# All six PV chunks between the two transposes, scores one step later

## The edit

All six `pv` chunks of a sequence stand together between `x1` and `x3`, with `turn` in their middle, one step later than before. `st` and `exp`, and all stages behind them, come one step later against `mx`; `st(b, 5)` stands at the start of the step after `st(b, 0)` to `st(b, 4)`. The lists of SyncE, GpSimd, ScalarE, VectorE and TensorE are put in another order. `QS`, `KS` and `VB` get a fifth buffer, which VectorE also fills at the start; `part1` to `part3` stay at four. The uses of `RING` for `QS`, `KS` and `VB` and of 2 for `Y` become `SLOTS` and `HELD`; these renamed uses are left out of the diff here. The loops run one or two steps longer.

```diff
@@ -27,6 +27,8 @@
 RING = 4
+SLOTS = 5
+HELD = 2
@@ -109,14 +111,14 @@
-        QS = [sb(f"QS{i}", [128, NH, S], BF16) for i in range(RING)]
-        KS = [sb(f"KS{i}", [128, NKV, KLEN], BF16) for i in range(RING)]
-        VB = [sb(f"VB{i}", [128, NB * NLO * 2, 2 * HD], F32) for i in range(RING)]
+        QS = [sb(f"QS{i}", [128, NH, S], BF16) for i in range(SLOTS)]
+        KS = [sb(f"KS{i}", [128, NKV, KLEN], BF16) for i in range(SLOTS)]
+        VB = [sb(f"VB{i}", [128, NB * NLO * 2, 2 * HD], F32) for i in range(SLOTS)]
...
             def step(t):
                 load_x(t)
-                spread_rec(t - 5)
-                send_max(t - 3)
+                spread_rec(t - 6)
                 q_rows(t - 1, 1, 1)
                 q_rows(t - 1, 1, 5)
                 k_rows(t - 1, 2)
                 q_rows(t - 1, 2, 0)
-                store_x(t - 21)
-                send_den(t - 4)
+                send_max(t - 3)
+                store_x(t - 22)
+                send_den(t - 5)
                 rows_free(t)
                 q_rows(t, 0, 2)
                 q_rows(t, 0, 3)
                 q_rows(t, 0, 4)
-                store_rec(t - 4)
                 k_rows(t, 0)
+                store_rec(t - 5)
                 k_rows(t, 1)
-            for t in range(B + 21):
+            for t in range(B + 22):
...
             def step(t):
+                low_max(t - 6)
                 inverse(t, 0)
-                divide(t - 8)
+                add_normed(t - 10, A2, s_a2, s_x1)
+                divide(t - 9)
+                inverse(t - 12, 3)
+                add_normed(t - 13, F2, s_f2, s_fin)
                 remainder(t - 3)
-                inverse(t - 9, 2)
-                add_normed(t - 12, F2, s_f2, s_fin)
-                low_max(t - 5)
-                inverse(t - 8, 1)
+                inverse(t - 10, 2)
                 third(t - 3)
-                inverse(t - 10, 3)
-                add_normed(t - 8, A2, s_a2, s_x1)
-
-            for t in range(B + 12):
+                inverse(t - 9, 1)
+            for t in range(B + 13):
...
             def step(t):
+                exp(t - 5, 5)
                 take_xn1(t)
-                exp(t - 4, 5)
+                norm(t - 7, 1, A1, A2, s_a2, s_x1)
+                take_turned(t - 3)
+                take_y(t - 5)
+                take_xn3(t - 8)
+                exp(t - 4, 0)
                 take_qk(t)
-                take_y(t - 4)
-                take_xn3(t - 7)
                 first_part(t)
-                exp(t - 3, 0)
+                exp(t - 4, 1)
                 take_v(t)
-                exp(t - 3, 1)
-                exp(t - 3, 2)
-                norm(t - 8, 3, F1, F2, s_f2, s_fin)
+                exp(t - 4, 2)
+                norm(t - 9, 3, F1, F2, s_f2, s_fin)
+                exp(t - 4, 3)
                 second_part(t)
-                exp(t - 3, 3)
-                exp(t - 3, 4)
-                take_turned(t - 2)
-                norm(t - 5, 1, A1, A2, s_a2, s_x1)
-
-            for t in range(B + 8):
+                exp(t - 4, 4)
+            for t in range(B + 9):
...
             def step(t):
+                take_f(t - 13)
+                maxima(t - 6, 1)
                 maxima(t - 6, 2)
-                norm_x1(t - 11)
+                norm_x1(t - 12)
+                spread_f(t - 13)
+                norm_x(t - 2)
+                spread_x(t)
+                moments(t - 13, 3)
+                moments(t, 0)
                 maxima(t - 6, 3)
                 maxima(t - 6, 4)
-                spread_x1(t - 10)
+                spread_x1(t - 11)
                 maxima(t - 6, 5)
                 maxima(t - 6, 6)
                 maxima(t - 6, 7)
-                moments(t - 10, 2)
+                moments(t - 11, 2)
+                invert_den(t - 9)
                 maxima(t - 6, 8)
+                take_a(t - 10)
                 maxima(t - 6, 9)
-                invert_den(t - 8)
-                take_a(t - 9)
+                spread_a(t - 10)
                 maxima(t - 6, 10)
-                spread_a(t - 9)
                 high_max(t - 6)
-                moments(t - 9, 1)
-                take_f(t - 11)
-                spread_x(t)
-                spread_f(t - 11)
-                moments(t, 0)
+                moments(t - 10, 1)
                 maxima(t - 5, 0)
-                maxima(t - 5, 1)
-                norm_x(t - 1)
-                moments(t - 11, 3)
...
             maxima(0, 0)
-            maxima(0, 1)
             moments(5, 0)
             fill(1)
-            norm_x(4)
             ternary()
             step(6)
             fill(2)
             step(7)
             fill(3)
-            for t in range(8, B + 11):
+            step(8)
+            fill(4)
+            for t in range(9, B + 13):
...
             def step(t):
-                ff(t - 8)
+                ff(t - 9)
                 mx(t - 2, 1)
-                pv(t - 4, 0)
+                st(t - 5, 5)
+                mx(t - 2, 2)
+                x1(t)
+                pv(t - 5, 0)
+                pv(t - 5, 1)
+                pv(t - 5, 2)
                 turn(t - 3)
-                pv(t - 4, 1)
-                pv(t - 4, 2)
-                pv(t - 4, 3)
-                x1(t)
-                mx(t - 2, 2)
-                st(t - 4, 5)
+                pv(t - 5, 3)
+                pv(t - 5, 4)
+                pv(t - 5, 5)
+                x3(t - 8)
+                st(t - 4, 0)
                 mx(t - 2, 3)
                 qk(t)
                 mx(t - 2, 4)
-                pv(t - 4, 4)
-                pv(t - 4, 5)
-                x3(t - 7)
                 mx(t - 2, 5)
-                st(t - 3, 0)
+                st(t - 4, 1)
                 mx(t - 2, 6)
                 v(t)
                 mx(t - 2, 7)
-                st(t - 3, 1)
+                st(t - 4, 2)
                 mx(t - 2, 8)
-                st(t - 3, 2)
+                op(t - 6)
+                st(t - 4, 3)
                 mx(t - 2, 9)
-                op(t - 5)
                 mx(t - 2, 10)
-                st(t - 3, 3)
                 mx(t - 1, 0)
-                st(t - 3, 4)
+                st(t - 4, 4)
             warm(WARM)
             pe.wait_ge(s_early, EARLY)
@@ -983,7 +990,7 @@
             v(1)
             constants()
             mx(0, 0)
-            for t in range(2, B + 8):
+            for t in range(2, B + 9):
```

More of the change, by code:

```diff
@@ L118, in build @@
         PT = [sb(f"PT{i}", [128, 1024], F32) for i in range(TILES)]
-        Y = [sb(f"Y_{i}", [128, NLO, S], F32) for i in range(2)]
+        Y = [sb(f"Y_{i}", [128, NLO, S], F32) for i in range(HELD)]
         den = [sb(f"den_{i}", [128, NLO * S // 16], F32) for i in range(2)]
@@ L202, in build @@
         s_fin = sem("s_fin")
-        EARLY, VCONST, MCONST, LATE, NEG = 16 * 5, 16 * 2, 16 * 2, 16 * 6, 16 * RING
+        EARLY, VCONST, MCONST, LATE, NEG = 16 * 5, 16 * 2, 16 * 2, 16 * 6, 16 * SLOTS
         STACK = 16 * 9
@@ L255, in rows_free @@
                 if on(b):
-                    free(sp, b, s_st_ps, CHUNKS, RING)
+                    free(sp, b, s_st_ps, CHUNKS, SLOTS)
             def q_rows(b, part, c):
@@ L265, in q_rows @@
                     r = BL + HD * c
-                    sp.dma_start(QS[i][r:r + HD, :, :], src[:, 0, :]).then_inc(s_stack[i], 16)
+                    sp.dma_start(QS[b % SLOTS][r:r + HD, :, :], src[:, 0, :]).then_inc(s_stack[i], 16)
             def k_rows(b, part):
@@ L275, in k_rows @@
                     r = BL + HD * c
-                    sp.dma_start(KS[i][r:r + HD * n].rearrange("r h s -> r (h s)"),
+                    sp.dma_start(KS[b % SLOTS][r:r + HD * n].rearrange("r h s -> r (h s)"),
                                  src[0:32 * n, 1, :].unsqueeze(1).broadcast_to([32 * n, COPIES, S]))\
@@ L283, in send_max @@
                     sp.wait_ge(s_mt, b + 1)
-                    sp.dma_start(QS[b % RING][MAXROW:MAXROW + 2, :, :], MpT[:]).then_inc(s_mrow, 16)
+                    sp.dma_start(QS[b % SLOTS][MAXROW:MAXROW + 2, :, :], MpT[:]).then_inc(s_mrow, 16)
             def send_den(b):
@@ L291, in send_den @@
                     free(sp, b, s_rec, bufs=2)
-                    sp.dma_start(den[i][:], Y[i][HD:128:2 * HD].rearrange("r a s -> r (a s)")).then_inc(s_den[i], 16)
+                    sp.dma_start(den[i][:], Y[b % HELD][HD:128:2 * HD].rearrange("r a s -> r (a s)")).then_inc(s_den[i], 16)
             def store_rec(b):
@@ L391, in divide @@
                     free(gp, b, s_op_ps, bufs=2)
-                    gp.tensor_tensor(yn[i][:], Y[i][:], rden[i][:], ALU.mult).then_inc(s_yn, 1)
+                    gp.tensor_tensor(yn[i][:], Y[b % HELD][:], rden[i][:], ALU.mult).then_inc(s_yn, 1)
             def low_max(b):
@@ L453, in take_y @@
                     act.wait_ge(s_pv, CHUNKS * b + CHUNKS)
-                    free(act, b, s_yn, bufs=2)
-                    nc.scalar.copy(Y[b % 2][:], ps_y[:]).then_inc(s_y, 1)
```

(20 more changed lines are left out.)

## What the kernel has to compute

```python
def attn(x, W_qkv, b_qkv, W_out, b_out):        # x: (32, 256, 128)
    q, k, v = jnp.split(x @ W_qkv + b_qkv, [128, 160], axis=-1)
    ...
    scores = jnp.einsum('bkgsd,bktd->bkgst', q, k) / np.sqrt(8)
    scores = jnp.where(causal, scores, -jnp.inf)
    y = jnp.einsum('bkgst,bktd->bkgsd', jax.nn.softmax(scores, axis=-1), v)
    ...
    return y @ W_out + b_out

x = x + layernorm(attn(layernorm(x), W_qkv, b_qkv, W_out, b_out))
x = x + layernorm(layernorm(x) @ ternary(weight).T * alpha + bias)
```

## The kernel as it stood

| | before |
|---|---|
| time, median of 2 runs | 442.18 us |
| profiled execution, its own time | 442.28 us |
| its span in the profile | 440.4 us |
| TensorE matmul busy (PE) | 384.4 us, 87% |
| TensorE weight load (PEld, overlaps PE) | 288.4 us, 65% |
| VectorE busy (DVE) | 359.1 us, 82% |
| ScalarE busy (ACT) | 329.4 us, 75% |
| GpSimd busy (POOL) | 302.1 us, 69% |

### One profiled run, no edit

How to read it: one execution, slowest core, us unless ns; L and a number is a source line. 1 busy time by engine, 2 the same in 40 slices (tenths; PEclk the granted TensorE clock), 3 DMA queues, 4 the chain that set the end, 5 groups by cost and what they waited for, 6 DMA issues and landing times.

```text
span 440.4 us, 19315 instructions
## 1 busy us (share of the span) xinstructions
PE 384.4 (87%) x7466; PEld 288.4 (65%) x7466; DVE 359.1 (82%) x1148; ACT 329.4 (75%) x610; POOL 302.1 (69%) x584
## 2 busy tenths in 40 slices
PE   6458889998989898999999999999999999899541
PEld 6325667666768676777777777777667767666330
DVE  5478875887988898989999999899899979896542
ACT  2313775886877898989998999899889989789521
POOL 3642233657676788877888888788878867757765
PEclk9755996998998999999999999999999999999855
DMA  7452443445353334333434334353544343411151
GB/s 203 95 99 55 87 97 67 92 96 105 95 107 88 80 65 96 71 83 80 84 83 88 79 84 111 84 107 86 103 82 106 84 102 86 97 44 56 55 164 48
DMA packets 72530, 39.58 MB, mean 90 GB/s; under 512 B 13272, under 2 KB 68280, under 8 KB 72440
## 3 DMA queue, kind: packets, MB, share of 16 engines
q1 hardware_dynamic: 71104, 37.70, 38.5%
q10 hardware_dynamic: 1336, 0.66, 0.6%
HBM read 13.67 MB, written 4.72 MB: 42 GB/s over the span
## 4 chain that ended last, share of the span: by engine, by line
PE 40%; DMA 27%; DVE 12%; issue 6%; SPq 5%; POOL 5%; ACT 4%; POOLq 0%; DVEq 0%; ACTq 0%
DMA QS<-MpT 12%; PE ps_mx L861 10%; PE ps_st L810 9%; PE ps_y L834 7%; DMA den<-Y 6%; DMA rec_dram<-rec 6%; DVE M L634 5%; PE ps_w L890 4%; PE ps_w L931 2%; PE ps_w L920 2%; PE ps_w L876 2%; POOL rstd L364 2%; DVE stats L599 2%; ACT PT L433 2%; SPq L266 1%
## 5 line engine op out<-in xcount | busy, mean ns | idle before, releaser
L634 DVE TENSOR_REDUCE M<-ps_mx 128x2 f32<-128x512 f32 (+3 forms) x352 | 211.9, 633 | 33.7 <-PE ps_mx L861 33.1
L433 ACT ACTIVATE PT<-ps_st 128x1024 f32<-128x1024 f32 (+1 forms) x192 | 162.5, 883 | 28.0 <-PE ps_st L810 22.9
L861 PE MATMUL ps_mx<-KS,QS 112*64 112x128 bf16 (+2 forms) x2560 | 138.9, 228 | 8.7 <-DVE M L634 7.0
L861 PEld LDWEIGHTS ps_mx<-KS,QS 112*64 112x64 bf16 x2560 | 95.1, 114 | 44.3 <-DVE M L634 18.9
L810 PE MATMUL ps_st<-QS,KS 114*64 114x256 bf16 (+1 forms) x1024 | 104.4, 306 | 16.6 <-DMA QS<-MpT 15.9
L364 POOL TENSOR_TENSOR rstd<-vareps,mhalf 128x2 f32<-128x2 f32 x128 | 91.7, 716 | 10.0
L834 PE MATMUL ps_y<-PT,VB 128*32 128x256 f32 (+3 forms) x2048 | 90.6, 303 | 0.6 <-ACT PT L433 0.4
L810 PEld LDWEIGHTS ps_st<-QS,KS 114*64 114x64 bf16 x1024 | 49.0, 112 | 22.7 <-DMA QS<-MpT 20.2
L834 PEld LDWEIGHTS ps_y<-PT,VB 128*32 128x32 f32 x2048 | 49.7, 109 | 12.9 <-issue 5.9
L392 POOL TENSOR_TENSOR yn<-Y,rden 128x512 f32<-128x512 f32 x32 | 40.7, 1272 | 12.9 <-DMA rden<-rec_dram 12.9
L406 POOL TENSOR_TENSOR rest<-QK,part 128x512 f32<-128x512 f32 x32 | 37.1, 1161 | 14.0 <-ACT part L462 14.0
(11 more groups left out here) (66 smaller groups left out, 505.9 us busy)
## 6 DMA issues: line engine op xcount, KB each, us to landing
QS<-part SPq DMA_DIRECT2D x192, 64.0 KB
rden<-rec_dram SPq DMA_DIRECT2D x32, 256.0 KB
X<-in_x SPq DMA_DIRECT2D x15, 256.0 KB, 3.6
out<-X SPq DMA_DIRECT2D x15, 256.0 KB, 3.8
KS<-part SPq DMA_DIRECT2D x32, 96.0 KB
KS<-part SPq DMA_DIRECT2D x32, 64.0 KB
KS<-part SPq DMA_DIRECT2D x32, 32.0 KB
QS<-MpT SPq DMA_DIRECT2D x32, 16.0 KB
```

What stands on the lines that cost most here:

```text
L433: nc.scalar.activation(PT[(b * CHUNKS + n) % TILES][:, 0:512 * banks], ps_st[n % 2][:, 0:banks, :].rearrange("p a c -> p (a c)"), ACT.Exp, ...
L634: nc.vector.tensor_reduce(M[b % 2][:].rearrange("p k g i -> p (k g) i")[:, 2 * kv:2 * kv + pairs, i], ps_mx[(b * BANKS + n) % 2][:, 0:pair ...
L861: last = pe.matmul(ps_mx[(b * BANKS + n) % 2][64 * one:64 * one + 64, at:at + w], q[:, h, BL * i:BL * i + BL], k[:, kv, blocks, :], start= ...
```

## On the chip

Run time went up by 10.0%.

| | before | after |
|---|---|---|
| time, median | 442.15 us (10 runs) | 486.19 us (11 runs) |
| ratio to before, 95% interval | | 1.0997 (1.0945 to 1.1049) |
| profiled execution, its own time / span | 442.28 / 440.4 us | 486.34 / 484.3 us |
| PE / DVE / ACT / POOL busy, us | 384.4 / 359.1 / 329.4 / 302.1 | 402.0 / 367.2 / 341.5 / 304.4 |
| first copy of Y to SBUF (ScalarE) | 54.37 us | 65.84 us |

A forecast was written before the change was run, and what follows sets the result against it. TensorE was taken to bound the kernel through its middle, filling all 10.94 us of a step, and early to wait mostly for the row of maxima. The sum was 442.2 - 12 - 6 + 7 = 431 us, range 417 to 445 us.

The forecast's parts named there:

- VectorE's 10.34 us of 10.94 "leave room": Middle steps: VectorE's 10.34 us leave room for saving about 0.2 us per step on TensorE, but for little more.
- a gain of 6 us: TensorE's full steps: two fewer entries into the product with v, about 0.2 us per step over some 29, 6 us.
- The wait for the row of maxima: TensorE, early: st's 15.9 us wait for the DMA out of MpT nearly vanishes; 12 us taken back.
- The depth: Drain and start: one more step of depth and one more buffer to fill cost 7 us together.
- The rival that was named: TensorE, every step: banks 9, 10, 0 on two PSUM buffers; adds about 15 us, ending at 446; no separate chance.

## Looking back

### Why the prediction was wrong

The prediction was 431 us against 442. The kernel took 486.19 us, 1.0997 times the time before (1.0945 to 1.1049).

- **The main cause is that all six chunks of PV stand together, ahead of x3, st 0 and qk.** Put into the kernel before with no stage moved a step (turn and st 5 ahead of them, ScalarE's list turned to fit), this order made 483.78 us of 441; the step more of depth alone, in the old order, made 441.6 us. With the change the median step is 12.75 us instead of 11.22, and the 31 steps from the first Y to the last take 389.35 us instead of 356.96, 32.4 us more; the remaining 11.5 us are the later start. Breaking the block a little did not help: with one bank of the maxima put into its middle and the next one ahead of qk the kernel took 495.42 us.
- **The step that failed is that VectorE's 10.34 us of 10.94 "leave room" for a TensorE that gets through its list faster.** The busy times of a step were read as the only limits, and what the block costs the other engines was put at nothing. TensorE's list did get shorter: PV with turn took 1.87 + 0.87 = 2.74 us in two places before and 2.51 us in one after, the 0.2 us a step that were forecast as a gain of 6 us. It bought nothing, since TensorE now waits. During PV, x3, st 0 and qk it gives VectorE one bank of maxima, from 192.63 to 197.31 us in one step; afterwards the banks come close together and TensorE waits for VectorE, 33.5 us instead of 7.0, and between 100 and 400 us 19.1 instead of 0.7. That loop takes 12.75 us though neither engine is full.
- **It is not that one loop alone.** Others of nearly its length lie behind it, and each passes through q and k, which are now made behind the whole block. With the round trip of the denominators left out the long steps went and the time was 472.3 us, with steps of 12.75. With VectorE's reductions halved instead it was 474.9 us, with steps of 12.70, held by the denominators through SyncE's list. With both, 461.7 us, steps of mostly 12.46 to 12.70, and GpSimd waiting 2.2 us a step for the second part of q and k. The kernel before with both left out took 409.7 us, with steps of 10.86 in its middle. Shown is that this order of TensorE's list costs the time, and which wait holds a step when another is taken away. How the 32.4 us divide among the loops is open. Not tested either is what the new order of the other engines' lists adds, whether qk ahead of the block would bring the step back, and whether any order with the block comes near 11 us.
- **The wait for the row of maxima went as forecast, and its size was nearly met.** It is gone from the waits, and with the later step alone the 31 steps took 13.7 us less, where 12 were forecast. But 10.3 of them came in the first eight steps; in the middle the median step stayed at 11.2 us, while VectorE's wait for the denominators grew from 9.0 to 24.9 us over the span. Of the 15.9 us that the prediction read as an early wait, 2.8 lay between 40 and 80 us.
- **The depth was mis-sized.** 7 us were taken for one more step of depth and the fifth buffers, two thirds of a step; the first Y came 11.5 us later with the change and 12.2 us later with the later step alone, a full step and more. Behind the last Y nothing changed, 29.1 us in both: the step is paid at the start, not in the drain. From 40 to 80 us the granted clock was also lower with the change, 0.74 instead of 0.88; how much of the 11.5 us that makes is open.
- **The rival that was named, that three banks of maxima back to back make TensorE wait for VectorE, had the wait right but not its reason.** Its price was 15 us; with these banks taken apart the kernel still took 486.9 us.

The Trainium skill, in "PSUM — Partial Sum Buffer", section "Engine vs sequencer instructions", calls the queues of ScalarE, VectorE and GpSimdE strict FIFO and says that matmuls start in program order. The trace agrees: with its reductions halved VectorE stood 2.21 us in front of the reciprocal, and the reduction of bank 8, which does not need it and whose matmuls had ended by 268.73 us, began only behind it, at 271.37 us.

### What to carry to other kernels

Where five engines with fixed lists hand buffers to each other, the step can be a loop through the lists that is longer than the largest busy time: here it was 12.75 us with no engine full, and with VectorE relieved to 123.61 us of 200 it was still mostly 12.46 to 12.70. Before work of one kind is put together, look for what the other engines get out of that engine during the block, and how much work they hold until it ends. After such a change, look first at whether any engine is still full in the middle: if none is, follow the chain of waits through one step and read the loop and its period from it.

### What was not expected of the hardware

SyncE's issue of a DMA took 0.61 to 0.82 us for rows of QS and KS, so six DMAs in a row in the loop through SyncE (four of rows, spread_rec and send_max) were 4.2 us, from 256.59 to the issue of den at 260.74. On the chain between 100 and 400 us the 16 KB of reciprocals took 2.70 to 4.31 us and the 16 KB of denominators 4.08 to 5.21 us to land, against 2.38 to 3.58 and 3.50 to 4.07 us in the kernel before; why was not tested.
